# One square root and one scaling per head pair over all 128 rows, in place of two over single rows

### What is the reference?

```python
h = _layernorm(x, axis=-1) * (1 + ca) + sa
# _L0_attn_ref
qkv = jnp.einsum('bnd,ed->bne', z, W_qkv)
...
scores = jnp.einsum('bhnd,bhmd->bhnm', q, kk) * scale
A = jax.nn.softmax(scores, axis=-1)
out = jnp.einsum('bhnm,bhmd->bhnd', A, v)
...
x = x + ga * _L0_attn_ref(h, L0_attn_W_qkv)
h = _layernorm(x, axis=-1) * (1 + cb) + sb
x = x + gb * _L0_ffn_ref(h, L0_ffn_w_gate, L0_ffn_w_up, L0_ffn_w_down)
```

### What does the change do?

The root over the sums of Q and the scaling by the negative K norm are each issued once a chunk, over all 128 rows, rather than once for each of the two heads over a single row (0 and 64). The two row stores stay as they were and both wait for the one scaling.

```diff
+            p.wait(S, "S", eT, qmm_tok[c])
+            if c >= 1:
+                p.wait(S, "S", eV, c8v_tok[c - 1])
+            p.wait(S, "S", eS)
+            p.inc(S.activation(qnr, npsq, AF.Sqrt), eS)
+            tok_qn = p.cnt[eS]
+            p.wait(V, "V", eS, tok_qn)
+            if c >= 1:
+                p.wait(V, "V", "dc8", c8d_tok[c - 1])
+            p.wait(V, "V", eV)
+            p.inc(V.tensor_scalar(c8s, qnr, Nq[:, c:c + 1], None, ALU.mult), eV)
+            c8v_tok[c] = p.cnt[eV]
             for par in range(2):
                 hh = 2 * c + par
                 rsl = slice(64 * par, 64 * par + 1)
-                p.wait(S, "S", eT, qmm_tok[c])
-                if c >= 1:
-                    p.wait(S, "S", eV, c8v_tok[c - 1])
-                p.wait(S, "S", eS)
-                p.inc(S.activation(qnr[rsl, :], npsq[rsl, :], AF.Sqrt), eS)
-                tok_qn = p.cnt[eS]
-                p.wait(V, "V", eS, tok_qn)
-                if c >= 1:
-                    p.wait(V, "V", "dc8", c8d_tok[c - 1])
-                p.wait(V, "V", eV)
-                p.inc(V.tensor_scalar(c8s[rsl, :], qnr[rsl, :],
-                                      Nq[rsl, c:c + 1], None, ALU.mult), eV)
-                tok_c8v = p.cnt[eV]
-                p.wait(Y, "Y", eV, tok_c8v)
+                p.wait(Y, "Y", eV, c8v_tok[c])
                 p.dma(Y, "Y", "dc8", C8h[hh:hh + 1, :], c8s[rsl, :])
-            c8v_tok[c] = p.cnt[eV]
             c8d_tok[c] = p.cnt["dc8"]
```

### What did one profiled run look like?

The page is one execution under the profiler, slowest core; times in us unless marked ns, Lnnn a source line. Parts: engine busy times, 40 slices in busy tenths (PEclk is TensorE's granted clock), DMA queues, the critical chain, the costliest instruction groups (busy, mean ns, idle before and its releaser), DMA issues.

```text
span 3710.2 us, 30045 instructions; the slowest of 8 cores (3685.6 to 3710.2 us)
## 1 busy us (share of the span) xinstructions
PE 2738.8 (74%) x8156; PEld 756.6 (20%) x8156; DVE 1645.8 (44%) x2453; ACT 1124.8 (30%) x1214; POOL 379.9 (10%) x701
## 2 busy tenths in 40 slices
PE   6537834999999999999999997122857857856856
PEld 1113310111111111111111111010312312312322
DVE  0266643434244333434234334668563464464454
ACT  0120035324233333323233332234241242242232
POOL 0000000101011111101011100000200200200210
PEclk9858965676666666676666666555967967967977
DMA  6449911112111111112111114321314314314323
GB/s 212 159 126 265 260 45 32 52 32 59 38 51 52 37 41 52 51 34 59 36 52 51 40 37 129 129 91 65 125 51 136 124 58 136 125 57 128 122 69 111
DMA packets 192775, 327.39 MB, mean 88 GB/s; under 512 B 135985, under 2 KB 136242, under 8 KB 178274
## 3 DMA queue, kind: packets, MB, share of 16 engines
q0 software_dynamic: 62352, 165.72, 15.3%
q1 hardware_dynamic: 130258, 159.75, 13.5%
HBM read 289.68 MB, written 42.01 MB: 89 GB/s over the span
## 4 chain that ended last, share of the span: by engine, by line
PE 57%; DVE 19%; DMA 11%; ACT 6%; issue 4%; DVEq 1%; POOL 1%; ACTq 0%; SPq 0%; POOLq 0%
PE sps L777 13%; PE sps L770 13%; PE avps L814 5%; PE dops L818 5%; PE dps L1431 4%; DMA tu<-ternu 4%; PE gps L1253 3%; PE ups L1257 3%; DVE gq L1363 3%; DVE vq L1390 2%; PE avps L810 2%; PE bcps L836 2%; DMA wc<-wqkvT 2%; PE modps L215 2%; DMA wmb<-wmod 1%
## 5 line engine op out<-in xcount | busy, mean ns | idle before, releaser
L786 ACT ACTIVATE PT<-sps 128x1024 bf16<-128x1024 f32 x512 | 523.8, 1023 | 516.6 <-PE sps L777 516.5
L843 DVE RECIPROCAL bcsb<-bcps 128x512 bf16<-128x512 f32 x64 | 214.9, 3358 | 955.7 <-PE bcps L836 928.0
L770 PE MATMUL sps<-c,onesb 1*128 1x512 bf16 x1024 | 516.5, 604 | 9.6 <-DMA c<-C8h 9.0
L777 PE MATMUL sps<-Qc,Kc 64*128 64x512 bf16 x1024 | 518.9, 608 | 0.0
L1253 PE MATMUL gps<-hA,tg 128*128 128x512 bf16 x1024 | 250.5, 387 | 188.9 <-DVE hA L1143 99.0
L814 PE MATMUL avps<-PT,Vc 128*64 128x512 bf16 x512 | 233.6, 456 | 22.8 <-ACT PT L786 22.8
L1376 PE MATMUL dps<-gq,td 128*128 128x512 bf16 x256 | 129.5, 608 | 161.8 <-DVE gq L1363 161.8
L1257 PE MATMUL ups<-hA,tu 128*128 128x512 bf16 x1024 | 247.2, 385 | 0.0
L818 PE MATMUL dops<-PT,onecb 128*1 128x512 bf16 x512 | 216.4, 423 | 0.0
L1275 ACT ACTIVATE sgb<-gpb 128x512 f32<-128x512 f32 x128 | 80.6, 629 | 438.0 <-DVE gpb L1267 438.0
L1431 PE MATMUL dps<-gq,td 128*128 128x512 bf16 x768 | 175.3, 391 | 33.4 <-DMA td<-ternd 33.3
(11 more groups left out here) (173 smaller groups left out, 2839.7 us busy)
## 6 DMA issues: line engine op xcount, KB each, us to landing
tg<-terng POOLq DMA_DIRECT2D x128, 256.0 KB, 2.9
tu<-ternu POOLq DMA_DIRECT2D x128, 256.0 KB, 3.0
td<-ternd POOLq DMA_DIRECT2D x32, 1024.0 KB, 6.7
wmb<-wmod SPq DMA_DIRECT2D x8, 2048.0 KB, 9.2
xs<-xT SPq DMA_DIRECT2D x16, 1024.0 KB, 6.1
mb<-wgT SPq DMA_DIRECT2D x8, 2048.0 KB, 11.5
mb<-wuT SPq DMA_DIRECT2D x8, 2048.0 KB, 10.7
mb<-wdT SPq DMA_DIRECT2D x8, 2048.0 KB, 9.0
```

The costliest lines, as they stand in the source:

```text
L770: p.inc(TE.matmul(sps[sp][:, n2 * 512:(n2 + 1) * 512], onesb[0:1, :], cb[0:1, cs:cs + 512], start=True, stop=False), eT)
L777: p.inc(TE.matmul(sps[sp][:, n2 * 512:(n2 + 1) * 512], lhsT, Qc[bp:bp + 64, q0:q0 + 512], start=False, stop=True, tile_position=(bp, 0)), eT)
L786: p.inc(S.activation(PT[hb][:, kt * 1024:(kt + 1) * 1024], sps[sp], AF.Exp, scale=0.125), eS)
L843: p.inc(V.reciprocal(bcsb, bcps[:]), eV)
```

### What were the times without the change?

| what | value |
|---|---|
| measured, median of 2 | 3722.06 us (3712.58 to 3731.54) |
| the profiled execution, its own time | 3711.77 us |
| its span on the slowest core | 3710.2 us (cores: 3685.6 to 3710.2) |
| mean granted TensorE clock, by core | 0.707 to 0.711 |
| PE busy / VectorE (DVE) / ScalarE (ACT) | 2738.8 us (74%) / 1645.8 us (44%) / 1124.8 us (30%) |
| chain that ended last: PE / DVE / DMA / ACT | 57% / 19% / 11% / 6% |

### What was predicted before the run?

The norm stage was taken as bound by a chain of waits through both one-row roots; 15.7 us saved less 0.2 us gave about 15.5 off 3722, placed a little lower at 3702 us, range 3689 to 3719.

### What happened to the run time?

New time over old: 0.9966, so close to no change.

| | before | changed |
|---|---|---|
| measured median | 3723.03 us (3708.98 to 3744.67, 41 runs) | 3711.76 us (3694.13 to 3732.85, 42 runs) |
| ratio | | 0.9966, 95% interval 0.9955 to 0.9977 |
| spans of the cores in the profiled execution | 3685.6 to 3710.2 us | 3673.1 to 3715.5 us |

By the ratio the changed kernel takes 12.7 us less than 3723.03 us, with an interval of 8.6 to 16.8 us: a small gain, well under 2%. A single profiled execution does not show it in its span: the changed one, 3715.5 us, is longer than the one before. So the stage has to be read by itself.

A forecast was written before the change was run, and what follows sets the result against it.

The forecast's parts named there:

- one ScalarE step of 1.96 us for each chunk: Norm stage: one 128-row root replaces two one-row roots, giving back one start-to-start step a chunk, 8 x 1.96 = 15.7 us.
- width costs nothing: Norm stage, ScalarE: a 128-row square root should take no longer than a one-row one, judged from 1909 against 1867 ns.
- the saved scalings must not be added again: Norm stage, VectorE: multiplies fall from 16 to 8 but lie beside the chain except the last; no further saving counted.
- The handover: End of the norm stage: both row stores wait for the same multiply, so the last is issued about 0.2 us later.
- The strongest way against it: Attention, 612 to 2350 us: shorter quiet stretch changes the granted clock; one hundredth less costs some 27 us, about 3733 us.
- The level: Whole kernel: likeliest time put a little below 3722 less 15.5, at 3702 us, since lower earlier times were near 3712.

### Why was the prediction right?

The prediction was a gain of about 15.5 us at 3702 us, within 3689 to 3719. The measured median is 3711.76 us against 3723.03, and by the ratio of the runs the gain is 12.7 us with an interval of 8.6 to 16.8: direction, size and range held.

- **Main cause: one ScalarE step of 1.96 us for each chunk was taken off a chain that nothing overlapped.** In the norm stage ScalarE, TensorE and VectorE take turns, and the chain ran through both one-row square roots of every chunk. With one root the distance from chunk to chunk fell from 14.92 to 12.98 us, and the stage from 127.63 to 112.58 us (medians of eight cores in one profiled execution each). With the wide root alone, the 16 one-row scalings left as they were, the stage was 113.53 us and the kernel 3715.66 us, against 3734.52 for the kernel before on that chip. With the wide scaling alone, and two one-row roots a chunk, the stage was 127.89 us and the kernel 3727.70 us. So the root is the cause, and the scaling adds only the last 0.95 us.
- **That width costs nothing was right, for these shapes.** It was taken from a Square over 128 rows (1909 ns) beside a one-row root (1867 ns), both over 2048 columns. The root over 128 rows took 1877 ns, and on VectorE the scaling went from 1275 to 1287 ns. The Trainium skill, page "ScalarE: Activation LUTs", section "Rules for kernel authors", budgets some 0.3 us (with the bias as a `[128,1]` pointer operand) plus 0.83 ns an element for an instruction there. By that, as an estimate with 2048 elements, one takes 2.0 us. The measured 1.87 to 1.88 us lie 6 to 7% under it, and they are near it only if the elements are those of one row, not of all 128.
- **That the saved scalings must not be added again was right.** Eight of them fell away, 20.4 us to 10.3 us of VectorE, and they moved the stage by under 1 us.
- **The handover was undersized.** For the last store, now issued behind the one scaling with its sibling, 0.2 us were set against the gain. That store was issued 0.33 us behind the end of the last scaling, where it had been 0.07, so 0.26 us later, but more followed. From the end of the last scaling to the first exponential the median over the cores went from 6.53 to 7.39 us, 0.86 us more. Of it 0.35 us lie before the issue of the load that reads C8h back (1.34 to 1.69), 0.2 us between that and the first matmul of attention (1.76 to 1.97), and 0.27 us between that matmul and ScalarE's table load for the exponential (2.11 to 2.38). The first two came back with the wide scaling alone (1.69, 1.97), in which the stores go the same way, so they go with the way the stores are issued. Against that, up to the end of the last scaling the stage shrank by 15.9 us, not 15.7: the last scaling began 0.24 us behind the end of its root, where it had been 0.53. In sum the stage gave 15.05 us where 15.5 were forecast.
- **The strongest way against it did not happen at the size feared.** It was that a shorter quiet stretch would change the granted clock of attention, at the price of 27 us for one hundredth. The norm stage ran at 0.50, the lower level of 1.2 GHz, in every kernel, and attention at 0.64, 0.65 and 0.65 over its first three stretches of 500 us in the kernel before, in the changed one, and in one whose norm stage had been lengthened to 302 us by issuing each wide root 13 times. There the added time arrived whole within a few us: against the kernel with the wide root alone, 186.9 us at the end for 188.6 us in the stage. What is left is small: attention was 1.9 us longer in the changed kernel's profiled execution (1638.0 us for 1636.1, medians of eight cores). The Trainium skill, page "TensorE: Matmul & The Clock Gate", section "What's actually happening", says that the array is throttled unless activity releases it. The trace agrees in this: the stage with PE busy 26 of 107 us has 0.50, attention with 94 of 100 us has more.
- **The level was placed too low by about 5.5 us.** Of the two times then known of the kernel before and its profiled run, the lower ones were given weight: 3702 us with a gain of 15.5 stands for a kernel before of 3717.5 us. Over 41 runs its median was 3723.03 us, near the 3722.06 of the first two. That the first median was so near is luck, as those two times were 19 us apart. Subtracting the stage's 15 us from it gives 3708, within 4 us of the measured median.

Whether the missing 2.4 us between the stage (15.05) and the whole (12.7) is real is not settled: the interval covers both, and the stretches ahead of and behind the stage scatter by 16 to 34 us between cores of one execution. The 1.9 us by which attention was longer would nearly make it up. Part of it goes with a lower granted clock on four of the eight cores in one stretch of 50 us (0.568 for 0.602). In the same 500 us of attention such a dip showed on two cores with the wide root alone, on none in the kernel before and with the wide scaling alone, and on one core after the stage of 302 us. So it was seen more often after the shorter stage, but not only there, and with one profiled execution of each kernel a cause is not shown.

### What carries over to other kernels?

Where engines take turns, count the start-to-start steps of the chain, not busy time. Here a square root on one row took as long as one on 128 rows over the same 2048 columns (1867 and 1877 ns), and so did a scaling (1275 and 1287 ns). So two such one-row instructions on rows of the same tile can be one wide instruction where the other rows may be written as well, and a whole step is won if the chain runs through it. Pairs of short instructions beside the chain can be left as they are. A gain of 0.4% is read from the length of the stage on all cores (scatter here under 1 us) before it is sought in the whole (scatter some 40 us), and an added multiple of the same step is a cheap test of whether it arrives at the end.

### What did the runs show of the hardware that was not expected?

- Between the first matmul of attention and ScalarE's table load lie 2.11 us in the kernel before and with the wide scaling alone, and 2.38 us in the changed kernel and with the wide root alone, within 0.01 us on all eight cores. In the changed kernel with each wide root issued 13 times it is 2.11 us again on all eight cores, so neither the width of the root nor that of the scaling causes it by itself. What does is open.
- A gap that is none. The chain of the kernel with twelve more roots shows a matmul group that seems to start 0.62 us behind its Square, where 0.24 us are usual:

```profile
539.86 1.92 ACT sqb L581
541.78 0.62 issue
542.40 1.50 PE nps L588 x3
...
544.06 2.30 DVE Nk L593
...
576.46 1.92 ACT sqb L581
578.38 0.24 issue
578.62 1.88 PE nps L588 x4
...
580.66 2.30 DVE Nk L593
```

The gap reads 0.62 us because one of the four matmuls, 0.4 us by the other group, seems to be missing from the records at its front (x3 for x4, 1.50 us for 1.88): the reduction behind it starts 544.06 - 541.78 = 2.28 us after the Square, and in the other chunk 580.66 - 578.38 = 2.28 us, too. So this gap is one of the trace and not of the chip.
